# Convolution stage: four buffers for the convolved q, four for k and v, and the transposes of two units together every second slot

**Profile.** One profiled execution on the slowest core, in us unless ns is written; L12 is line 12 of the kernel. 1 busy time (PEld: TensorE's weight loads), 2 busy tenths in 40 slices (PEclk: granted clock), 3 DMA queues, 4 the chain that ended last, 5 costly groups with the idle time before them and its releaser, 6 DMA issues. The chain is left out here.

```text
span 5344.4 us, 113880 instructions
## 1 busy us (share of the span) xinstructions
PE 5036.1 (94%) x41044; PEld 2830.0 (53%) x41044; DVE 2674.7 (50%) x6362; ACT 2132.1 (40%) x4422; POOL 1039.5 (19%) x847
## 2 busy tenths in 40 slices
PE   7999999999979999999999999999999989999998
PEld 6787778878753333333333333333333356666666
DVE  5444444444434343343434334343343388888887
ACT  3333343433423334333333433334333345445554
POOL 3223131221300000000000000000000046666666
PEclk9999999999989999999999999999999989999999
DMA  6656566665544555555555554555555487877775
GB/s 245 286 237 265 235 259 270 249 274 240 238 158 121 130 128 126 130 123 128 123 126 125 126 129 120 133 126 128 131 124 130 110 245 264 269 264 263 258 255 194
DMA packets 418036, 999.75 MB, mean 187 GB/s; under 512 B 29696, under 2 KB 292704, under 8 KB 376928
## 3 DMA queue, kind: packets, MB, share of 16 engines
q1 hardware_dynamic: 346650, 930.39, 55.1%
q10 hardware_dynamic: 71334, 68.69, 4.1%
HBM read 567.39 MB, written 455.00 MB: 191 GB/s over the span
## 5 line engine op out<-in xcount | busy, mean ns | idle before, releaser
L973 PE MATMUL ps_conv<-grid,band 128*64 128x512 f32 x9216 | 2183.6, 615 | 178.2 <-ACT grid L900 145.5
L973 PEld LDWEIGHTS ps_conv<-grid,band 128*64 128x64 f32 x9216 | 627.7, 140 | 1333.3 <-issue 1043.2
L1155 POOL TENSOR_TENSOR q_norm_lo<-q_raw,q_norm_hi 128x512 fp32r<-128x512 f32 x320 | 415.1, 1331 | 2971.9 <-ACT q_norm_hi L1184 2971.9
L908 ACT ACTIVATE kv_agg<-ps_conv 128x512 f32<-128x512 f32 x512 | 304.6, 595 | 864.4 <-PE ps_conv L973 864.4
L607 PE MATMUL ps_qkv<-xh,wq_hi_of_half 128*128 128x512 f32 x1536 | 614.9, 400 | 20.8 <-DVE xl L581 11.4
L607 PE MATMUL ps_qkv<-xl,wq_hi_of_half 128*128 128x512 f32 x1536 | 605.7, 394 | 0.0
L607 PE MATMUL ps_qkv<-xh,wq_lo_of_half 128*128 128x512 f32 x1536 | 602.6, 392 | 0.0
L900 ACT ACTIVATE grid<-grid_left 64x544 f32<-64x544 f32 x768 | 497.3, 648 | 53.0 <-ACT q_agg L913 27.3
L913 ACT ACTIVATE q_agg<-ps_conv 128x512 f32<-128x512 f32 x256 | 152.9, 597 | 770.5 <-DMA relu_q_agg<-q_agg 575.1
L1417 PE MATMUL ps_y<-q_norm_hi,mt_hi 128*128 128x512 f32 x1024 | 418.5, 409 | 42.7 <-DVE x_y L1296 42.7
L851 DVE COPY kt_agg<-ps_tr 128x512 f32<-128x512 f32 x128 | 88.6, 692 | 696.9 <-PE ps_tr L982 696.9
(11 more groups left out here) (118 smaller groups left out, 5772.5 us busy)
## 6 DMA issues: line engine op xcount, KB each, us to landing
grid_left<-grid_left SPq DMA_DIRECT2D x384, 306.0 KB, 4.6
grid<-grid_right SPq DMA_DIRECT2D x384, 272.0 KB, 5.5
xraw<-in_x SPq DMA_DIRECT2D x32, 2048.0 KB, 10.7
relu_q<-qbuf SPq DMA_DIRECT2D x32, 2048.0 KB, 11.6
relu_q_agg<-q_agg ACTq DMA_DIRECT2D x256, 256.0 KB, 3.8
x_y<-in_x SPq DMA_DIRECT2D x32, 2048.0 KB, 13.4
out<-x_y SPq DMA_DIRECT2D x32, 2048.0 KB, 8.6
window<-kernels_displaced SPq DMA_DIRECT2D x93, 476.5 KB
```

The lines of the kernel that those rows point to most:

```text
L908: nc.scalar.activation(kvf[s % 3][:], ps_c[s % RING][:], ACT.Relu if jj == 0 else ACT.Copy).then_inc(s_ev, 1)
L973: last = nc.tensor.matmul(ps_c[s % RING][side * G64:(side + 1) * G64, :], band[jj][:, side, r], x, start=(r == 0), stop=(r == STRIPS - 1))
L1155: nc.gpsimd.tensor_tensor(nl[c % 2][:, t], qraw(c)[:, t], nh[c % 2][:, t].bitcast(F32), ALU.subtract).then_inc(s_nl, 1)
```

**Old kernel.**

| | before |
|---|---|
| time, median of 3 | 5339.77 us |
| profiled execution: own time / span | 5346.09 us / 5344.4 us |
| TensorE busy over the span | 5036.1 us (94%) |
| VectorE, ScalarE busy | 2674.7 us (50%), 2132.1 us (40%) |
| 1,600 to 4,270 us: TensorE busy, granted clock | 2520.15 us of 2670.00, 0.98 |
| 1,600 to 4,270 us: DMA share, rate | 0.52, 126 GB/s |

**Computes.**

```python
qkv = jnp.einsum('bchw,oc->bohw', x, w_qkv)
dw = jax.lax.conv_general_dilated(qkv, w_dw, ..., padding=[(2, 2), (2, 2)], feature_group_count=3 * TD)   # 5x5
agg = jnp.einsum('bgihw,goi->bgohw', dw.reshape(B, 3 * HEADS, 8, H, W), w_pw...).reshape(B, 3 * TD, H, W)
t = jnp.concatenate([qkv, agg], axis=1).reshape(B, 2 * HEADS, 3 * 8, H * W)
q, k, v = relu(t[:, :, :8]), relu(t[:, :, 8:16]), t[:, :, 16:]
v = concat([v, ones], axis=2)
vk = jnp.einsum('bhen,bhdn->bhed', v, k)
out = jnp.einsum('bhed,bhdn->bhen', vk, q)
out = out[:, :, :-1] / (out[:, :, -1:] + EPS)
return x + batchnorm(jnp.einsum('bchw,oc->bohw', out, w_proj))
```

**Change tried.** The k/v buffers go from three to four and the q buffers from two to four, each q buffer with its own semaphore for the store. The transposes of units s-3 and s-2 are made together in odd slots s from 3 to 17, eight in a row after the convolution, instead of four in every slot from 2 to 17. ScalarE copies the even unit out in the odd slot, one slot later than before; VectorE copies the odd unit out in the same slot as before.

```diff
+    QRING = 4
+    KVRING = 4
-        kvf = [m.sb(f"kv_agg{i}", [P, BANK]) for i in range(3)]
-        qf = [m.sb(f"q_agg{i}", [P, 2, PLANE]) for i in range(2)]
+        kvf = [m.sb(f"kv_agg{i}", [P, BANK]) for i in range(KVRING)]
+        qf = [m.sb(f"q_agg{i}", [P, 2, PLANE]) for i in range(QRING)]
...
-                        act.wait_ge(s_tp, h * UNITS + max(s, 2))
-                        nc.scalar.activation(kvf[s % 3][:], ps_c[s % RING][:],
+                        act.wait_ge(s_tp, h * UNITS + max(s - KVRING + 3, 2))
+                        nc.scalar.activation(kvf[s % KVRING][:], ps_c[s % RING][:],
...
-                        act.wait_ge(s_qst[pair % 2], h * (16 * NPAIR // 2) + 16 * (pair // 2 + 1))
-                        nc.scalar.activation(qf[pair % 2][:].rearrange("p b n -> p (b n)"), ps_c[s % RING][:],
+                        act.wait_ge(s_qst[pair % QRING], h * (16 * NPAIR // QRING) + 16 * (pair // QRING + 1))
+                        nc.scalar.activation(qf[pair % QRING][:].rearrange("p b n -> p (b n)"), ps_c[s % RING][:],
...
-                    act.dma_start(dst.rearrange("b h p n -> (h p) b n"), qf[pair % 2][:]).then_inc(s_qst[pair % 2], 16)
+                    act.dma_start(dst.rearrange("b h p n -> (h p) b n"), qf[pair % QRING][:]).then_inc(s_qst[pair % QRING], 16)
...
-                        if 2 <= s < UNITS + 2 and s % 2 == 0:
-                            even_unit(h, s - 2)
+                        if 3 <= s < UNITS + 3 and s % 2 == 1:
+                            even_unit(h, s - 3)
...
-                                                   kvf[u % 3][:, t * P:(t + 1) * P], keep["ident"][:])
+                                                   kvf[u % KVRING][:, t * P:(t + 1) * P], keep["ident"][:])
...
-                        if 2 <= s < UNITS + 2:
+                        if 3 <= s < UNITS + 3 and s % 2 == 1:
+                            transposes(h, s - 3)
                             transposes(h, s - 2)
```

More of the change, by code:

```diff
@@ L746, in phase2_agg @@
         s_g = m.sem("vkb_read")
-        s_qst = [m.sem(f"q_agg{i}_stored") for i in range(2)]
+        s_qst = [m.sem(f"q_agg{i}_stored") for i in range(QRING)]
         def load_window(eng, h, jj):
@@ L945, in _ @@
                 act.sem_inc(s_ev, RING)
-                for i in range(2):
+                for i in range(QRING):
                     act.sem_inc(s_qst[i], 16)
@@ L955, in _ @@
                 body(n_heads - 1, True)
-                for i in range(2):
-                    act.wait_ge(s_qst[i], 16 * (n_heads * NPAIR // 2 + 1))
+                for i in range(QRING):
+                    act.wait_ge(s_qst[i], 16 * (n_heads * NPAIR // QRING + 1))
             @block.tensor
```

**Forecast.** TensorE was taken to set the pace of the convolution stage, standing still only where ScalarE's grid copy is late. From 5340 us, 218 us for waits and slow matmuls and 40 for pairing, 258 together, gave 5082 us, range 5045 to 5150.

**Effect.** The kernel now needs 5.5% less time.

The kernel takes 5044.16 us (median of 4 runs, 5042.14 to 5045.06) against 5339.96 us before: a ratio of 0.9448, 95% interval 0.9432 to 0.9464. The profiled execution took 5042.14 us, its span is 5040.4 us.

A forecast was written before the change was run, and what follows sets the result against it.

The forecast's parts named there:

- the diagnosis: q slots: with two buffers a store has one slot of about 2.6 us for a 3.8 us median landing; four leave three.
- the waits and the slow matmuls behind them: Convolution stage: TensorE loses 7.6 us a head, 243 us in all, to late grid copies; 218 us expected back.
- The expected rest: q slots: the part of the 243 us beyond nine tenths stays, with stores that land late in bursts of loads.
- the pairing of the transposes: Slots with transposes: pairing saves eight switches a head at 0.22 us each, at most 56 us, 40 counted.
- at most: Upper limit of 56 us put on the saving from eight fewer transpose switches a head.
- The way to a slower kernel: q slots' DMA full, transposes wait for late copy-outs, 0.8 us eight times a head: 5505 us; slower by over 0.2%: 0.03.

**Why the prediction was right, and where its sum was off.**

The main cause of the gain is that in the q slots nothing waits for stores of q any more: ScalarE did, and TensorE waited for ScalarE. Before, a store went out only after the next pair had been read and had to land before the pair after that, so its landing (3.8 us in the median) had one slot of 2.57 us; ScalarE stood and was late with the grid copy that TensorE needed. With the four q buffers alone the kernel took 5121.78 us against 5343.06, 221 of the 296 us. With two buffers and only the store moved one slot earlier it took 5124.73 us. So the diagnosis, one slot too little for the landing, is shown from both sides.

Why a landing did not fit into one slot can be seen in the last head of the kernel before, which has no loads of a next head's grid beside its stores. All eight stores landed in 2.1 us, no read of q waited for one, and the convolutions of its last four q slots ran through, with two buffers and the late issue. The first row is of those stores (4,250 to 4,276 us), the second of TensorE:

```profile
DMA to landing us min/median/max: 2.1/2.1/2.1
4261.81 10.52 PE L973 MATMUL ps_conv<-grid,band 128*64 128x512 f32 x48
```

In each of the other 31 heads the read of the third pair waited for a store. This points to two things together, loads that made the landing long and the slot that the store lost; that it is the loads is read from this one head, and no run took them away.

The forecast was 5082 us. In it, the waits and the slow matmuls behind them were put at 7.6 us a head, 243 us in all, with nine tenths, 218 us, coming back. The mechanism held. That the term came out at 221 is partly luck, two errors that cancel: the whole loss was 226 us by the spans, 7.3 us a head in 31 heads and nothing in the last, and all of it came back, not nine tenths. The expected rest, stores landing too late in bursts of loads, did not show: the stores did land later after the change (4.5 us in the median against 3.8; the longest 9.3 against 9.4), but no read waited for one.

That the waits cost more than their own length was right and can now be split. With four q buffers alone the convolution lost 146.5 us of idle time and 79.4 us of busy time: about half a microsecond of slow matmuls for each one of waiting. The granted clock over 1,650 to 3,950 us, 0.97 before and 1.00 with four q buffers, accounts for most of the 79.4: 0.03 of 2,167.58 busy us is about 65 us, an estimate from rounded values. In the kernel before, the stretches behind one wait of 3.36 us show it, by the granted clock in the column before the DMA share: 0.52 for the first 3.29 us, which is the level of 1.2 GHz, then 1.00, the level of 2.4 GHz:

```profile
2930.41:2933.70 3.29, 3.29 (x8) 1.01 (x10) 0.88 (x2) 0.86 (x2) 0.00 (x0) 0.52 0.58 134
2933.70:2944.00 10.30, 10.30 (x50) 3.37 (x48) 2.34 (x10) 6.11 (x11) 0.00 (x0) 1.00 0.65 185
```

On this the Trainium skill, "TensorE: Matmul & The Clock Gate", section "HAM oscillation — how this bites in real kernels", describes a kernel whose short bursts of matmuls are cut by waits for DMA and which pays for the lower clock again after every one. The trace agrees in part: slow matmuls came with the waits, but not behind each of them; with the pairing alone, 24 matmuls behind a wait of 2.45 us ran at the full pace.

The term that was mis-sized is the pairing of the transposes, eight in a row every second slot in place of four in every slot. The four transposes of a unit add 0.74 us to a slot; a pace of about 0.13 us was taken to explain 0.52 of them, and 0.22 was left for the switch between the two kinds of matmuls, hence at most 56 us in 256 pairs, and 40 counted. The pairing is worth 0.30 us a pair, 77 us in 256 pairs; the spans of the kernels with and without it, both with four q buffers, differ by 5118.5 - 5040.4 = 78.1 us. The pace came from the length of one group of four, which contains part of the switch: in the group at 2862.77 us of the kernel before, the transposes start 0.17, 0.11 and 0.11 us apart, 0.13 in the mean. Measured from group to group, the second four transposes add (6.32 - 2 x 2.57) - 0.74 = 0.44 us, 0.11 each; four at that pace explain 0.44 of the 0.74 us, and 0.30 is the switch. The "at most" was thus no bound, and the 38 us by which 5082 was too high are mostly this term. The four k/v buffers, which came with the pairing, were not run without it; with three of them, four q buffers and no pairing TensorE was busy 2299.64 of 2300 us, so there was no wait left that a fourth could have removed.

The two parts are not independent. With two q buffers the pairing alone brought 45 us (5298.26), since 48 us came back as idle time of TensorE (it waited 190.9 us for the grid copy, not 145.5) and 17 us of slow matmuls fell away; why the waits grew is open. On top of four q buffers it brings its full 78 us of span. The prediction added the terms as if each stood alone; that was harmless only because the buffers took the waits away.

The way to a slower kernel that the forecast named, full DMA engines in the q slots and pairs of transposes waiting for a late copy-out, did not happen: over 1,650 to 3,950 us the DMA share rose from 0.52 to 0.59, TensorE was busy 2298.43 of 2300 us, and the transposes had no idle time before them (0.0 us):

```profile
1650.00:3950.00 2300.00, 2298.43 (x18776) 941.00 (x18774) 1022.44 (x2835) 1008.36 (x1734) 0.00 (x0) 1.00 0.59 143
```

The Trainium skill, "Perfetto Trace Analysis", section "Optimization Strategy", says that a bubble that repeats on the engine that should be busy can mean too few buffers. The trace agrees in that the bubble came in head after head and four buffers removed it; the run with the earlier store shows that here the hold on the two buffers was too long in the first place.

**What to carry to other kernels.**

Count in slots how long a ring gives a store: from its issue, not from the write of the buffer, to the write that needs the buffer again. An issue moved one slot earlier can be worth as much as two more buffers (5124.73 and 5121.78 us here), and a helper engine may keep waiting, 261.8 us here, as long as the engine that sets the pace has slack for it. Whether the earlier store together with the pairing makes the two extra q buffers needless was not run. Take the cost of a switch between two kinds of matmuls from start to start of groups of different length, not from the length of one group; and expect that small savings on the engine that sets the pace can come back as waits while something slower holds it in some stretch, as 48 of 77 us did here.

**What the runs showed of the hardware.**

The switch from the convolution's matmuls (128x64 weights) to the transposes (128x128) and back cost 0.30 us beside the transposes' own 0.11 us each, and was nowhere visible as idle time: the list of groups has 0.0 us before the transposes in both kernels. What in the switch takes the time is not shown.

A store of 256 KB landed in 2.1 us in the last head of the kernel before, alone in the queues, and in 3.8 us in the median over the stage, where loads of the grid ran beside it.

How long a wait was did not alone decide whether slow matmuls followed. In the run with the pairing alone, 24 convolution matmuls behind a wait of 2.73 us took 7.07 us (granted clock 0.76), while 24 behind a wait of 2.45 us took the full 5.37:

```profile
2507.31 7.07 PE L975 MATMUL ps_conv<-grid,band 128*64 128x512 f32 x24 [2.73 <-ACT grid L902]
...
2673.15 5.37 PE L975 MATMUL ps_conv<-grid,band 128*64 128x512 f32 x24 [2.45 <-ACT grid L902]
```

Yet in the kernel before, a wait of 2.27 us was followed by 12 matmuls in 4.49 us, where 2.80 are due, at a granted clock of 0.61:

```profile
2858.35 4.49 PE L973 MATMUL ps_conv<-grid,band 128*64 128x512 f32 x12 [2.27 <-ACT grid L900]
```
